# Perceiver layer: turned keys stored as 32-bit words, merged key-split operations, and context programs without loops

## The chip, the cores and the metric

The kernel runs on one core of one Trainium2 chip. The metric is the device time of one execution in microseconds. Each engine (TensorE or PE, VectorE or DVE, ScalarE or ACT, GpSimd or POOL, SyncE or SP) has an instruction stream of its own, and the streams meet only at semaphores.

## What is computed

A layer in three blocks, in float32, on 256 tokens of 256 channels: a cross-attention over 4,096 context tokens plus the 256 latents, a delta-rule block with an MLP, and a top-1 mixture of eight experts. The change lies in the first block only, in the part that makes keys and values:

```python
xn = layernorm(x, ln_x_g, ln_x_b)                # context, 4096 x 192
ln = layernorm(latents, ln_l_g, ln_l_b)          # 256 x 256
q = ln @ Wq.T
kv = jnp.concatenate([xn @ Wkv.T, ln @ Wlkv.T], axis=1)   # 4352 keys and values
k, v = (kv[..., :INNER], kv[..., INNER:])        # 4 heads of 64
qn = rmsnorm(q, qn_g) * SCALE
kn = rmsnorm(k, kn_g)
attn = jnp.einsum('bhid,bhjd->bhij', qn, kn)     # masked, softmax, then times v
```

Keys are held as two float16 numbers each, a high part and the rest (low part), so that float16 matmuls give nearly float32 products.

## The kernel before, in words

**Tiling.** The 4,352 keys are worked in 17 groups of 256 (`PAIR`), 16 of context (`NCP`) and a last one of latents (`NPAIR` is 17). A group `g` uses buffer `s = g % 2` of most tiles, and the context slots `c = g % 4` (`NSLOT`). The five engines run one software pipeline, each with a step function of its own:

- SP, `reload` and `copy_high` (lines 363 to 376): loads group g + 4 into the slot that group g leaves, and copies the finished high parts `keyB[0:64]` of group g - 3 to `keyA` by a transfer on chip.
- PE, `pe_step` (line 1436): `keys_values` for g (line 1316, 24 float32 matmuls, keys to bank s, values to bank 2 + s), `turn_keys` for g - 2 (line 1405, eight float16 transposes to bank 4 + s), `first_scores` for g - 5 (line 1413).
- DVE, `dve_step`: `raw_keys` g (L908, two operations), `ctx_stats` g + 1 (L887), `sum_squares` g (L928), `ctx_aggr` g + 1 (L892), `group_max` g - 5 (L939), `ctx_rstd` g + 1 (L899), `key_scale` g (L932, L934).
- ACT, `act_step`: `values` g (L593, two operations), `square` g (L624), `high` g - 1 (L617, two operations: float32 to float16), `value_high` g (L602), `deviation` g + 1 (L607), `key_norm` g (L628), `store_keys` g - 2 (L633: the turned keys from bank 4 + s to `keyB`, 1,024 float16 elements per partition).
- POOL, `pool_step`: `value_low` g - 1 (L495), `low` g - 1 (L484, two operations: the scaled key minus its high part), `scale_keys` g (L489).

**Order.** The order on each engine is written out by hand. POOL's `low` waits for ACT's `high`; PE's `turn_keys` waits for `low`; PE's next `keys_values` stands behind `turn_keys`; `raw_keys` waits for `keys_values`; `square` waits for `raw_keys`, `sum_squares` for `square`, `scale_keys` for `key_scale`, and `high` for `scale_keys`. Steps 0 to 6 are written out, with extra work for the queries (L514, L670, L880, L881) in steps 0 to 4. Steps 7 to 14 run in a hardware loop: two passes of four steps on PE and DVE, four passes of two steps on ACT and POOL. SP has two passes of four. Step 15 is written out again, and the latent group 16 follows with a tail of its own, after which the attention proper (L1489 onwards) begins. In a loop, addresses of `keyB`, `keyA`, `val16` and `pmax` are computed from the loop's register.

Of the kernel before, what the change touches and what calls it, by code (L numbers as in the profile page):

```python
# [16 lines left out]
P = 128  # L17
# [68 lines left out]
def perceiver_layer(nc, x, ctx, ctxT, mask, wkvT, wqT, wlkvT, woT, gates, lrw, outw, w1, w2, gateT, wi, wo,  # L86
                    rows, cols, cols_ctx, consts, levels, key_ones, out):
    with ExitStack() as stack:
# [58 lines left out]
        key16 = v(take(HEADS * 2 * NKEY, F16), "p (h o k) -> p h o k", h=HEADS, o=2)  # L147
# [204 lines left out]
        def _(sp):  # L352
            def load_ctx(g, s):
                sp.dma_start(ctxn[s], cn[bass.ds(g, 1)].rearrange("g p t c -> p (g t) c")
                             ).then_inc(sem(f"ctx_in{s}"), 16)
                load_turned(g, s)

            def load_turned(g, s):
                for half in lane:
                    sp.dma_start(ctxt[s][half], cT[bass.ds(g, 1)].rearrange("g p k n -> p (g k) n")  # L360
                                 ).then_inc(sem(f"block_in{s}"), 16)

            def reload(g, s):

                sp.wait_ge(sem("ctx_stats"), g + 1)
                sp.dma_start(ctxn[s], cn[bass.ds(g + NSLOT, 1)].rearrange("g p t c -> p (g t) c")
                             ).then_inc(sem(f"ctx_in{s}"), 16)
                sp.wait_ge(sem("kv_mm"), g + 1)
                load_turned(g + NSLOT, s)

            def copy_high(g):

                sp.wait_ge(sem("keyB_done"), 16 * (g + 1))
                sp.wait_ge(sem("keyA_in"), 16 * (g + 1))
                sp.dma_start(keyA[0:DH, :, bass.ds(g * PAIR, PAIR)], keyB[0:DH, :, bass.ds(g * PAIR, PAIR)]
                             ).then_inc(sem("keyA_in"), 16)
# [12 lines left out]
            for g in range(NSLOT):  # L389
                reload(g, g)  # L390
                if g == 3:
                    copy_high(0)
# [8 lines left out]
            with sp.Fori(1, NCP // NSLOT - 1) as it:  # L401
                for s in range(NSLOT):
                    reload(NSLOT * it + s, s)
                    copy_high(NSLOT * it + s - 3)
# [45 lines left out]
        def _(pool):  # L450
# [41 lines left out]
            def value_low(g, s):  # L492
                pool.wait_ge(sem("vhi_done"), g + 1)
                room = val16[:, bass.ds(2 * g, 2)]
                pool.tensor_tensor(room[:, :, :, VL:VL + DH], v(v32[:, s], "p t (h d) -> p t h d", h=HEADS),  # L495
                                   room[:, :, :, 0:DH], ALU.subtract).then_inc(sem("vlo_done"), 1)

            def pool_step(g, s):
                if not isinstance(g, int) or 1 <= g < NPAIR + 1:
# [16 lines left out]
            with pool.Fori(0, 4) as it:  # L516
                for k in range(2):
                    pool_step(2 * it + 7 + k, (7 + k) % 2)
            pool_step(NCP - 1, 1)
# [49 lines left out]
        def _(act):  # L569
# [17 lines left out]
            def values(g, s):  # L587
                act.wait_ge(sem("kv_mm"), g + 1)
                act.wait_ge(sem("rs_ready"), g + 1)
                if not isinstance(g, int) or g >= 2:  # L590
                    act.wait_ge(sem("vlo_done"), g - 1)
                for t in range(2):
                    ins = act.activation(v32[:, s, t], bank[2 + s][:, t * C:(t + 1) * C], ACT.Copy,  # L593
                                         scale=rs[:, s, t:t + 1])
                ins.then_inc(sem("v_done"), 1)

            def value_high(g, s):
                if isinstance(g, int) and g == NPAIR - 1:
# [3 lines left out]
                act.activation(val16[:, bass.ds(2 * g, 2), :, 0:DH], v(v32[:, s], "p t (h d) -> p t h d", h=HEADS),  # L602
                               ACT.Copy).then_inc(sem("vhi_done"), 1)
# [5 lines left out]
            def high(g, s):  # L609
                if isinstance(g, int) and g == NPAIR - 1:  # L610
# [3 lines left out]
                if not isinstance(g, int) or g >= 2:  # L614
                    act.wait_ge(sem("key_tr"), g - 1)
                for t in range(2):
                    ins = act.activation(k16[:, s, t, :, 0:DH], v(kh[:, s, t], "p (h d) -> p h d", h=HEADS), ACT.Copy)  # L617
                ins.then_inc(sem("hi_done"), 1)

            def square(g, s):  # L620
                act.wait_ge(sem("kraw"), g + 1)
                if not isinstance(g, int) or g >= 2:
                    act.wait_ge(sem("ss_ready"), g - 1)
# [7 lines left out]
            def store_keys(g, s):  # L631
                act.wait_ge(sem("key_tr"), g + 1)
                act.activation(keyB[:, :, bass.ds(g * PAIR, PAIR)],  # L633
                               v(bank[4 + s].bitcast(F16), "p (h k) -> p h k", h=HEADS), ACT.Copy
                               ).then_inc(sem("keyB_done"), 16)

            def act_step(g, s):

                def has(p, n):
                    return not isinstance(p, int) or 0 <= p < n  # L640
# [19 lines left out]
            for g in range(7):  # L660
# [12 lines left out]
            with act.Fori(0, 4) as it:  # L673
                for k in range(2):
                    act_step(2 * it + 7 + k, (7 + k) % 2)
            act_step(NCP - 1, 1)
# [109 lines left out]
        def _(dve):  # L786
# [108 lines left out]
            def ctx_rstd(g, s):  # L895
                dve.wait_ge(sem("sd_ready"), g + 1)
                if not (isinstance(g, int) and g < 2):
# [3 lines left out]
            def raw_keys(g, s):  # L901
                dve.wait_ge(sem("kv_mm"), g + 1)
                dve.wait_ge(sem("rs_ready"), g + 1)
                if not (isinstance(g, int) and g < 2):
# [31 lines left out]
            def group_max(n, i, banks, s):  # L936

                dve.wait_ge(sem("x_done"), n + 1)
                dve.tensor_reduce(pmax[:, :, bass.ds(i, 1)], v(bank[banks + s], "p (a k) -> p a k", a=2), AX.X, ALU.max  # L939
                                  ).then_inc(sem("max_done"), 1)  # L940

            def dve_step(g, s, c):

                def has(p, n):
                    return not isinstance(p, int) or 0 <= p < n
# [21 lines left out]
            for g in range(7):  # L967
# [5 lines left out]
            with dve.Fori(0, 2) as it:  # L973
                for k in range(NSLOT):
                    dve_step(NSLOT * it + 7 + k, (7 + k) % 2, (7 + k) % NSLOT)
            dve_step(NCP - 1, 1, NSLOT - 1)
# [309 lines left out]
        def _(pe):  # L1286
# [83 lines left out]
            def keys_values(g, s, c, between=None):  # L1370
                if not (isinstance(g, int) and g < 2):
# [22 lines left out]
            def turn_keys(g, s):  # L1394
                if isinstance(g, int) and g == NPAIR - 1:
# [3 lines left out]
                if not (isinstance(g, int) and g < 2):  # L1399
                    pe.wait_ge(sem("keyB_done"), 16 * (g - 1))  # L1400
                if isinstance(g, int) and g == 0:
# [7 lines left out]
            def max_scores(h, i, n, banks, s):  # L1409
                if not (isinstance(n, int) and n < 2):  # L1410
                    pe.wait_ge(sem("max_done"), n - 1)
                for a in range(2):
                    ins = pe.matmul(bank[banks + s][:, a * T:(a + 1) * T], qT_max[0:KR, h, a * P:(a + 1) * P],  # L1413
                                    keyA[0:KR, h, bass.ds(i * PAIR, PAIR)], start=True, stop=True)
                ins.then_inc(sem("x_done"), 1)

            def first_scores(g, s):
                if isinstance(g, int) and g == 0:
                    pe.wait_ge(sem("qT_ready"), 1)
                    pe.wait_ge(sem("mrow_in"), 16 * HEADS)  # L1420
                if isinstance(g, int) and g == NCP - 1:
# [14 lines left out]
            def pe_step(g, s, c):  # L1436

                def has(p, n):
                    return not isinstance(p, int) or 0 <= p < n
# [8 lines left out]
            for g in range(7):  # L1448
# [7 lines left out]
            with pe.Fori(0, 2) as it:  # L1456
                for k in range(NSLOT):
                    pe_step(NSLOT * it + 7 + k, (7 + k) % 2, (7 + k) % NSLOT)
            pe_step(NCP - 1, 1, NSLOT - 1)
# [370 lines left out]
```

## Time and profile before

| what | value |
|---|---|
| median of 3 runs | 277.54 us (277.22 to 278.54) |
| the profiled execution's own time | 278.15 us |
| its span in the trace | 276.0 us |
| key and value stage, up to the first `scores` matmul | 0 to 90.4 us |
| attention, delta rule, MLP and experts | 90.4 to 276.0 us |
| busy: PE, DVE, ACT, POOL | 90%, 62%, 58%, 48% of the span |

Times in the trace count from the span's start. In a timeline row the first number is the start, the second the time from the start of the first to the end of the last of the operations merged in that row, `x2` their number, and a bracket names what ended an idle time before the row. An operation's successor on the same engine can start before its recorded end, so what one operation takes of its engine is read from start to start.

### The profile page before, as it was taken

Reading aid. Unit: us, or ns where it says so; the run is one execution under the profiler, and the core shown is the slowest. Engines: PE = TensorE matmul, PEld = TensorE weight load, DVE = VectorE, ACT = ScalarE, POOL = GpSimd, SP = SyncE. Lnnn points to the kernel's source line nnn. Section 1 sums busy time; section 2 is a strip of 40 time slices with the busy share of each in tenths; the row PEclk is TensorE's granted clock in tenths of the full one; section 3 lists DMA queues with packets and bytes.
Section 4 is the critical chain, followed back from the end, with each engine's and each line's share of the span. In section 5 each row is a group of like instructions: output and inputs, shape, how many; then the busy total and the mean of one; then the engine's idle time right before and its main releaser. Section 6 shows DMA issues by size and latency. Waiting matters only on the chain.

```text
span 276.0 us, 6393 instructions
## 1 busy us (share of the span) xinstructions
PE 247.7 (90%) x2329; PEld 188.3 (68%) x2329; DVE 169.9 (62%) x486; ACT 159.4 (58%) x312; POOL 131.3 (48%) x133
## 2 busy tenths in 40 slices
PE   7897789999997899999998978998789999999984
PEld 5675577777785688998887756787557734555552
DVE  3858588878878888898863246567357537222102
ACT  1156989999987799999999930211010323233211
POOL 2106899998974477878988833440022300000000
PEclk9999999999999999999999999999999999999999
DMA  6998967775221997450904629950000004087501
GB/s 119 219 215 170 251 168 187 199 193 126 39 42 25 289 392 318 141 188 7 316 7 132 194 66 373 411 236 4 0 0 2 0 2 152 7 299 269 189 0 38
DMA packets 35062, 41.28 MB, mean 150 GB/s; under 512 B 2904, under 2 KB 31320, under 8 KB 34904
## 3 DMA queue, kind: packets, MB, share of 16 engines
q1 hardware_dynamic: 34168, 40.26, 48.8%
q10 hardware_dynamic: 868, 0.66, 1.1%
q8 instruction: 17, 0.28, 0.4%
q14 instruction: 9, 0.07, 0.1%
HBM read 38.53 MB, written 0.26 MB: 141 GB/s over the span
## 4 chain that ended last, share of the span: by engine, by line
PE 46%; DVE 14%; ACT 12%; POOL 8%; issue 7%; DMA 1%; POOLq 0%; DVEq 0%; ACTq 0%
PE banks L1309 8%; PE banks L1741 7%; PE banks L1702 5%; ACT S L696 4%; POOL S L484 4%; PE banks L1515 4%; PE banks L1413 4%; PE banks L1489 3%; PE banks L1490 3%; POOL R L495 3%; PE banks L1323 3%; ACT banks L704 2%; PE banks L1518 2%; DVE S L939 1%; ACT S L624 1%
## 5 line engine op out<-in xcount | busy, mean ns | idle before, releaser
L532 POOL TENSOR_TENSOR S<-S 128x768 f16<-128x768 f32 (+1 forms) x34 | 54.8, 1614 | 15.0 <-ACT S L700 15.0
L939 DVE TENSOR_REDUCE S<-banks 128x2 f32<-128x512 f32 (+1 forms) x68 | 46.0, 683 | 3.1 <-PE banks L1413 1.6
L696 ACT ACTIVATE S<-banks 128x1024 f16<-128x1024 f32 x34 | 35.3, 1038 | 3.7 <-PE banks L1490 3.2
L1489 PE MATMUL banks<-S,R 66*128 66x256 f16 x136 | 32.0, 272 | 2.4 <-DVE S L1037 1.5
L1490 PE MATMUL banks<-S,R 128*128 128x256 f16 x136 | 32.1, 273 | 0.0
L1515 PE MATMUL banks<-R,S 128*128 128x129 f16 x272 | 28.2, 220 | 1.5 <-POOL S L532 1.0
L1309 PE MATMUL banks<-S 128*128 128x256 f32 (+3 forms) x112 | 25.6, 374 | 4.0 <-DVE S L1082 1.9
L700 ACT ACTIVATE S<-banks 128x768 f32<-128x768 f32 (+1 forms) x34 | 27.4, 807 | 0.0
L1518 PE MATMUL banks<-R,S 128*128 128x65 f16 x272 | 27.2, 192 | 0.0
L1413 PE MATMUL banks<-R,S 66*128 66x256 f16 (+1 forms) x134 | 25.3, 272 | 1.2 <-DMA R<-R 1.1
L1515 PEld LDWEIGHTS banks<-R,S 128*128 128x128 f16 x272 | 24.1, 97 | 3.1 <-POOL S L532 1.5
L1037 DVE TENSOR_TENSOR S<-banks,S 128x256 f16<-128x256 f32 (+1 forms) x34 | 14.9, 440 | 17.1 <-ACT banks L704 12.6
L1309 PEld LDWEIGHTS banks<-S 128*128 128x128 f32 (+1 forms) x112 | 18.4, 176 | 9.2 <-ACT S L584 3.5
L484 POOL TENSOR_TENSOR S<-S 128x256 f16<-128x256 f32 x32 | 20.8, 671 | 7.7 <-ACT S L617 7.5
L1518 PEld LDWEIGHTS banks<-R,S 128*128 128x128 f16 x272 | 24.0, 97 | 0.3
L1316 PE MATMUL banks<-S 64*128 64x256 f32 x192 | 23.2, 386 | 1.1 <-DMA S<-in_ctxT_dram 1.1
L463 POOL TENSOR_TENSOR rstd<-var_eps,mhalf 128x2 f32<-128x2 f32 x7 | 5.5, 795 | 39.2 <-DVE var_eps L813 33.1
L584 ACT ACTIVATE S<-banks 128x256 f32<-128x256 f32 (+2 forms) x7 | 2.8, 399 | 35.3 <-PE banks L1297 23.5
L1316 PEld LDWEIGHTS banks<-S 64*128 64x128 f32 x192 | 17.9, 187 | 4.7 <-DVE S L862 1.5
L495 POOL TENSOR_TENSOR R<-S,R 128x512 f16<-128x512 f32 (+1 forms) x17 | 19.2, 1127 | 3.8 <-DVE R L994 2.7
L489 POOL TENSOR_TENSOR S<-S,small 128x512 f32<-128x512 f32 x16 | 16.7, 1044 | 6.6 <-DVE small L934 6.6
L1323 PE MATMUL banks<-ones,id 128*128 128x256 f16 x154 | 18.6, 273 | 0.0
(222 smaller groups left out, 504.3 us busy)
## 6 DMA issues: line engine op xcount, KB each, us to landing
R<-in_wo_dram SPq DMA_DIRECT2D x11, 1024.0 KB, 5.9
R<-in_wi_dram SPq DMA_DIRECT2D x6, 1024.0 KB, 12.1
wi_res<-in_wi_dram SPq DMA_DIRECT2D x5, 1024.0 KB, 11.6
S<-in_ctxT_dram SPq DMA_DIRECT2D x16, 192.0 KB, 4.3
R<-R SPq DMA_DIRECT2D x16, 128.0 KB, 2.5
S<-in_ctx_dram SPq DMA_DIRECT2D x8, 192.0 KB, 5.5
R<-in_ctxT_dram SPq DMA_DIRECT2D x8, 192.0 KB, 3.6
wi_res<-in_ctxT_dram SPq DMA_DIRECT2D x8, 192.0 KB, 4.6
```

Of the source, the lines that this page charges most:

```text
L484: ins = pool.tensor_tensor(k16[:, s, t, :, DH:2 * DH], a, k16[:, s, t, :, 0:DH], ALU.subtract)
L495: pool.tensor_tensor(room[:, :, :, VL:VL + DH], v(v32[:, s], "p t (h d) -> p t h d", h=HEADS), room[:, :, :, 0:DH], ALU.subtract).then_inc ...
L532: pool.tensor_tensor(p_lo[:, k % PV_RING, 0:n], prob[:, k % PROB_RING, 0:n], p_hi[:, k % PV_RING, 0:n], ALU.subtract).then_inc(sem("plo0_d ...
L696: act.activation(p_hi[:, k % PV_RING], both, ACT.Exp, scale=1.0 / (RANGE * RANGE)).then_inc(sem("exp_high"), 1)
L939: dve.tensor_reduce(pmax[:, :, bass.ds(i, 1)], v(bank[banks + s], "p (a k) -> p a k", a=2), AX.X, ALU.max).then_inc(sem("max_done"), 1)
L1309: ins = pe.matmul(dst, lhsT[k], rhs[k], start=k == 0, stop=k == n - 1)
L1316: ins = pe.matmul(dst[l], stationary[half, k], moving[half, k], start=k == 0, stop=k == NCK - 1)
L1413: ins = pe.matmul(bank[banks + s][:, a * T:(a + 1) * T], qT_max[0:KR, h, a * P:(a + 1) * P], keyA[0:KR, h, bass.ds(i * PAIR, PAIR)], start ...
L1489: pe.matmul(into[:, t * T:(t + 1) * T], keyA[0:KR, h, at], qT_exp[0:KR, h], start=True, stop=False)
L1490: ins = pe.matmul(into[:, t * T:(t + 1) * T], keyB[:, h, at], qT_hh[:, h], start=False, stop=True)
L1515: pe.matmul(bank[4 + h % 2][:, a * VD:a * VD + VL + DH], p_hi[:, s, at], values[:, 0:VL + DH], start=i == 0 and t == 0 and a == 0, stop=la ...
L1518: ins = pe.matmul(bank[4 + h % 2][:, a * VD:a * VD + VL], p_lo[:, s, at], values[:, 0:VL], start=False, stop=last, skip_group_check=True)
```

## The change

`keyB` gets a second view, `keyB_words`, in which two neighbouring float16 keys are one float32 word. `store_keys` copies 512 float32 words from the bank in place of 1,024 float16 elements: the same bytes to the same place. `high` on ACT and `low` on POOL become one operation of 512 elements in place of two of 256. All hardware loops of the context stage (SP, POOL, ACT, DVE, PE) are written out, so that each address is a constant. The order of the work on each engine and all waits stay the same. The tail's `last_low` on DVE (two operations) is not touched.

```diff
-        key16 = v(take(HEADS * 2 * NKEY, F16), "p (h o k) -> p h o k", h=HEADS, o=2)
+        key_room = take(HEADS * NKEY)
+        key16 = v(key_room.bitcast(F16), "p (h o k) -> p h o k", h=HEADS, o=2)
+        keyB_words = v(key_room, "p (h o k) -> p h o k", h=HEADS, o=2)[:, :, 1]
...
             def low(g, s):
                 pool.wait_ge(sem("hi_done"), g + 1)
-                for t in range(2):
-                    a = v(kh[:, s, t], "p (h d) -> p h d", h=HEADS)
-                    ins = pool.tensor_tensor(k16[:, s, t, :, DH:2 * DH], a, k16[:, s, t, :, 0:DH], ALU.subtract)
-                ins.then_inc(sem("lo_done"), 1)
+                pool.tensor_tensor(k16[:, s, :, :, DH:2 * DH], v(kh[:, s], "p t (h d) -> p t h d", h=HEADS),
+                                   k16[:, s, :, :, 0:DH], ALU.subtract).then_inc(sem("lo_done"), 1)
...
             def high(g, s):
...
-                for t in range(2):
-                    ins = act.activation(k16[:, s, t, :, 0:DH], v(kh[:, s, t], "p (h d) -> p h d", h=HEADS), ACT.Copy)
-                ins.then_inc(sem("hi_done"), 1)
+                act.activation(k16[:, s, :, :, 0:DH], v(kh[:, s], "p t (h d) -> p t h d", h=HEADS), ACT.Copy
+                               ).then_inc(sem("hi_done"), 1)
...
             def store_keys(g, s):
                 act.wait_ge(sem("key_tr"), g + 1)
-                act.activation(keyB[:, :, bass.ds(g * PAIR, PAIR)],
-                               v(bank[4 + s].bitcast(F16), "p (h k) -> p h k", h=HEADS), ACT.Copy
+                act.activation(keyB_words[:, :, g * P:(g + 1) * P], v(bank[4 + s], "p (h k) -> p h k", h=HEADS), ACT.Copy
                                ).then_inc(sem("keyB_done"), 16)
...
-            for g in range(7):
+            for g in range(NCP):
                 act_step(g, g % 2)
...
-            with act.Fori(0, 4) as it:
-                for k in range(2):
-                    act_step(2 * it + 7 + k, (7 + k) % 2)
-            act_step(NCP - 1, 1)
...
-            for g in range(7):
+            for g in range(NCP):
                 if g == 0:
                     keys_values(0, 0, 0, latents_turned)
                     latent_queries()
                 else:
                     pe_step(g, g % 2, g % NSLOT)
                 if g == 4:
                     turn_q()
-            with pe.Fori(0, 2) as it:
-                for k in range(NSLOT):
-                    pe_step(NSLOT * it + 7 + k, (7 + k) % 2, (7 + k) % NSLOT)
-            pe_step(NCP - 1, 1, NSLOT - 1)
```

POOL, DVE and SP lose their loops in the same way.

## Rows read from the trace of the kernel before

**Rows 1.** One stretch: length, busy PE, PEld, DVE, ACT, POOL, clock, DMA share, GB/s
```profile
43.05:80.27 37.22, 36.07 (x331) 28.50 (x332) 31.13 (x106) 36.58 (x90) 34.13 (x41) 1.00 0.52 132
```
**Rows 2.** Timeline of ACT without a pause, among it one whole step (g = 3)
```profile
28.18 0.72 ACT L617 ACTIVATE S<-S 128x256 f16<-128x256 f32 x2 [0.88 <-POOL S L489]
...
31.47 0.82 ACT L593 ACTIVATE S<-banks,small 128x256 f32<-128x256 f32 x2
...
32.70 0.72 ACT L617 ACTIVATE S<-S 128x256 f16<-128x256 f32 x2
33.31 0.62 ACT L602 ACTIVATE R<-S 128x512 f16<-128x512 f32 x1
33.83 0.29 ACT L607 ACTIVATE small<-small,eps_c 128x2 f32<-128x2 f32 x1
...
34.12 1.01 ACT L633 ACTIVATE R<-banks 128x1024 f16<-128x1024 f16 x1
35.02 0.84 ACT L593 ACTIVATE S<-banks,small 128x256 f32<-128x256 f32 x2
```
**Rows 3.** Timeline of POOL: an early step, and steps of the loop
```profile
28.11 1.13 POOL L495 TENSOR_TENSOR R<-S,R 128x512 f16<-128x512 f32 x1
29.19 1.30 POOL L484 TENSOR_TENSOR S<-S 128x256 f16<-128x256 f32 x2
...
61.40 1.04 POOL L489 TENSOR_TENSOR S<-S,small 128x512 f32<-128x512 f32 x1
...
65.63 1.04 POOL L489 TENSOR_TENSOR S<-S,small 128x512 f32<-128x512 f32 x1
...
69.18 1.04 POOL L489 TENSOR_TENSOR S<-S,small 128x512 f32<-128x512 f32 x1
...
72.96 1.04 POOL L489 TENSOR_TENSOR S<-S,small 128x512 f32<-128x512 f32 x1
73.96 1.13 POOL L495 TENSOR_TENSOR R<-S,R 128x512 f32 x1
75.24 1.30 POOL L484 TENSOR_TENSOR S<-S 128x256 f16<-128x256 f32 x2 [0.15 <-ACT S L617]
```
**Rows 4.** Timeline of DVE: steps 4 to 6, and the end of the loop
```profile
37.72 0.17 DVE L899 RECIPROCAL small<-small 128x2 f32<-128x2 f32 x1 [0.40 <-ACT small L607]
...
39.54 0.88 DVE L908 SCALAR_TENSOR_TENSOR S<-banks,small,S 128x256 f32<-128x256 f32 x2
...
41.18 0.69 DVE L928 TENSOR_REDUCE small<-S 128x8 f32<-128x512 f32 x1 [0.24 <-ACT S L624]
...
42.77 0.20 DVE L934 RECIPROCAL small<-small 128x8 f32<-128x8 f32 x1
42.99 0.88 DVE L908 SCALAR_TENSOR_TENSOR S<-banks,small,S 128x256 f32<-128x256 f32 x2
...
72.67 0.20 DVE L934 RECIPROCAL small<-small 128x8 f32<-128x8 f32 x1
...
76.79 0.88 DVE L908 SCALAR_TENSOR_TENSOR S<-banks,small,S 128x256 f32<-128x256 f32 x2 [0.35 <-PE banks L1316]
```
**Rows 5.** Timeline of PE in step 14
```profile
73.11 0.62 PE L1405 MATMUL banks<-id,S 128*128 128x128 f16 x8
73.56 0.38 PE L1413 MATMUL banks<-R,S 66*128 x2
73.88 2.86 PE L1316 MATMUL banks<-S,wi_res 64*128 64x256 f32 x24
76.67 0.62 PE L1405 MATMUL banks<-id,S 128*128 128x128 f16 x8
```
**Rows 6.** Timeline of DVE in the tail
```profile
86.64 0.69 DVE L939 TENSOR_REDUCE S<-banks 128x2 f32<-128x512 f32 x1 [0.17 <-PE banks L1413]
```
**Rows 7.** DMA queue of instruction fetches: packets, MB, share of 16 engines' span
```profile
q8 instruction: 17, 0.28, 0.4%
```
**Rows 8.** Chain that ended last: the copy of the last high parts
```profile
83.72 2.45 DMA R<-R
```

More of the change, by code:

```diff
@@ L388, in _ @@
                 load_ctx(g, g)
[L389 to L392, printed above, removed]
+            for g in range(NCP - NSLOT):
+                reload(g, g % NSLOT)
+                if g >= 3:
+                    copy_high(g - 3)
                 if g == 1:
@@ L498, in pool_step @@
             def pool_step(g, s):
-                if not isinstance(g, int) or 1 <= g < NPAIR + 1:
+                if 1 <= g < NPAIR + 1:
                     value_low(g - 1, 1 - s)
@@ L589, in values @@
                 act.wait_ge(sem("rs_ready"), g + 1)
-                if not isinstance(g, int) or g >= 2:
+                if g >= 2:
                     act.wait_ge(sem("vlo_done"), g - 1)
@@ L597, in value_high @@
             def value_high(g, s):
-                if isinstance(g, int) and g == NPAIR - 1:
+                if g == NPAIR - 1:
                     act.wait_ge(sem("vl_done"), 2)
@@ L609, in high @@
             def high(g, s):
-                if isinstance(g, int) and g == NPAIR - 1:
+                if g == NPAIR - 1:
                     act.wait_ge(sem("last_khat"), 1)
@@ L639, in has @@
                 def has(p, n):
-                    return not isinstance(p, int) or 0 <= p < n
+                    return 0 <= p < n
                 if has(g, NCP):
@@ L896, in ctx_rstd @@
                 dve.wait_ge(sem("sd_ready"), g + 1)
-                if not (isinstance(g, int) and g < 2):
+                if g >= 2:
                     dve.wait_ge(sem("v_done"), g - 1)
@@ L903, in raw_keys @@
                 dve.wait_ge(sem("rs_ready"), g + 1)
-                if not (isinstance(g, int) and g < 2):
+                if g >= 2:
                     dve.wait_ge(sem("khat"), g - 1)
@@ L944, in has @@
                 def has(p, n):
-                    return not isinstance(p, int) or 0 <= p < n
+                    return 0 <= p < n
                 if has(g, NCP):
@@ L966, in _ @@
             dve.wait_ge(sem("bw_done"), 1)
-            for g in range(7):
+            for g in range(NCP):
                 dve_step(g, g % 2, g % NSLOT)
@@ L1370, in keys_values @@
             def keys_values(g, s, c, between=None):
-                if not (isinstance(g, int) and g < 2):
+                if g >= 2:
                     pe.wait_ge(sem("kraw"), g - 1)
@@ L1394, in turn_keys @@
             def turn_keys(g, s):
-                if isinstance(g, int) and g == NPAIR - 1:
+                if g == NPAIR - 1:
                     pe.wait_ge(sem("last_lo"), 1)
@@ L1398, in turn_keys @@
                     pe.wait_ge(sem("lo_done"), g + 1)
-                if not (isinstance(g, int) and g < 2):
+                if g >= 2:
                     pe.wait_ge(sem("keyB_done"), 16 * (g - 1))
-                if isinstance(g, int) and g == 0:
+                if g == 0:
                     pe.wait_ge(sem("q_scaled"), 1)
@@ L1409, in max_scores @@
             def max_scores(h, i, n, banks, s):
-                if not (isinstance(n, int) and n < 2):
+                if n >= 2:
                     pe.wait_ge(sem("max_done"), n - 1)
@@ L1413, in max_scores @@
                     ins = pe.matmul(bank[banks + s][:, a * T:(a + 1) * T], qT_max[0:KR, h, a * P:(a + 1) * P],
[L1414 removed]
+                                    keyA[0:KR, h, i * PAIR:(i + 1) * PAIR], start=True, stop=True)
                 ins.then_inc(sem("x_done"), 1)
             def first_scores(g, s):
[L1418 removed]
+                if g == 0:
                     pe.wait_ge(sem("qT_ready"), 1)
                     pe.wait_ge(sem("mrow_in"), 16 * HEADS)
[L1421 removed]
+                if g == NCP - 1:
                     pe.wait_ge(sem("keyA_late"), 1)
@@ L1438, in has @@
                 def has(p, n):
-                    return not isinstance(p, int) or 0 <= p < n
+                    return 0 <= p < n
                 if has(g, NPAIR):
@@ L1447, in _ @@
             pe.wait_ge(sem("wprep_done"), 1)
-            for g in range(7):
+            for g in range(NCP):
                 if g == 0:
```

30 lines of the change are left out of this document (9 added, 21 removed).

## The prediction

> **What bounds the kernel now.** The window view by stretches comes first. From 43.05 to 80.27 us (L489 of group 5 to L489 of group 15, ten steps of the pipeline) ACT is busy 36.58 of 37.22 us and PE 36.07, POOL 34.13, DVE 31.13, at full TensorE clock [rows 1]. PE's busy share is no proof, since its ends are modelled, so the timelines decide. ACT's shows what a step takes when nothing is waited for: from one L593 to the next 35.02 - 31.47 = 3.55 us [rows 2]. POOL in the loop goes from L489 (72.96) to L495 (73.96) to L484 (75.24); the 1.28 us between the last two hold a wait of 0.15 for ACT's L617 [rows 3], where an early step without that wait took 29.19 - 28.11 = 1.08 [rows 3]. So POOL would be done in about 3.3 us, and waits for ACT. PE's transposes in turn follow POOL's L484: 76.67 against 75.24 + 1.30 [rows 3, 5]. The fast steps of the loop take 3.56 us (73.11 to 76.67, [rows 5]), which is ACT's 3.55: **ACT sets the pace**, with POOL and PE close behind. But the ten groups took 37.22 us [rows 1], 3.72 each. The excess of 10 x 0.16 = 1.6 us lies in single steps: by POOL's L489 one took 4.23 (61.40 to 65.63), the next 3.55, the next 3.78 (69.18 to 72.96) [rows 3]. Every second step is long, as ACT and POOL turn back after two, and the longest is where PE, DVE and SP turn back too, after four.
>
> **The change, part by part.** I count three stretches, by L489 of POOL: the queries' steps (up to 43.05), the steady steps (to 80.27) and the tail (to the first scores at 90.4).
>
> *Prices.* `store_keys` now takes 0.90 us of ACT (35.02 - 34.12) for 1,024 elements. ACT's nearest operation of 512 elements is L602, 33.83 - 33.31 = 0.52 [rows 2]. If the price goes by elements, the store falls by 0.38; if it goes by bytes, by nothing: these are the ends. I take 0.38, since the 512 elements of L602 against 256 of L617 (0.61 / 2 = 0.305, rows 2) show ACT's time growing with elements, on one and the same float32 input. `high` falls from 0.61 (33.31 - 32.70) to L602's 0.52, the same kind of copy into the same kind of gapped float16 tile: 0.09. `low` falls from 1.30 to L495's 1.13, also a float32 minus its float16 part [rows 3]: 0.17. Its ends are 0 and, by the 0.09 of ACT's like merge, little above 0.17. ACT's step becomes 3.55 - 0.38 - 0.09 = 3.08, POOL's 3.3 - 0.17 = 3.15.
>
> *What is late next.* Not those engines, but two rings. The first is DVE with ACT: L908, then ACT's square, then L928 (which sat idle 0.24 for it although ACT answered at once), on to L934 and the next L908. Where DVE waited for nothing else it took 42.99 - 39.54 = 3.45 us [rows 4], and the change touches none of it. The second goes over three groups: L908 to L934 3.23 (42.77 - 39.54, rows 4); to POOL's L489 0.29 (72.96 - 72.67, rows 3, 4); L495 1.00 later [rows 3]; L484 1.08 later [rows 3]; PE's transposes 1.43 later before (76.67 - 75.24), now 1.43 - 0.17 = 1.26; the matmuls of the group after next behind them 0.77 (73.88 - 73.11, rows 5); and L908 of that group 2.91 after their start (76.79 - 73.88, rows 4, 5). Together 3.23 + 0.29 + 1.00 + 1.08 + 1.26 + 0.77 + 2.91 = 10.54, for three groups: **3.51 us each**. That is above 3.45 and is what I take. Ends: 3.45 (the first ring alone) and 3.56 (as the fast steps now).
>
> *Steady stretch.* Ten groups at 3.51 are 35.1 in place of 37.22: 2.1 us less (1.6 to 2.7). In it is the loops' excess of 1.6, taken as gone with the loops; of the pace alone come 0.5.
>
> *Queries' stretch.* From 28.18 on ACT works without a pause until DVE's L899 at 37.72, which waited for it [rows 2, 4]. That piece of ACT holds two `store_keys` (0.76) and three `high` (0.27), and ACT's own start at 28.18 waited for POOL's L489 [rows 2], which comes one `low` and one `high` earlier (0.26). Together 1.29. DVE, whose ring allows no step under 3.45, lets most of it through. I take 1.1; ends 0.4 (if the context's transfers or the query copies hold it) and 1.3.
>
> *Tail.* DVE sets the order here with its reductions and subtractions, and only the wait of 0.17 before L939 [rows 6] and 0.09 of the last `high` can go: 0.25. The copy of 2.45 us [rows 8] starts 0.38 earlier, and PE, its user, then finds DVE late. Ends 0 and 0.8 (two stores at 0.38 if DVE holds nothing up).
>
> *Loops and DMA.* The transfers, their sizes and their order on SP stay; each slot is loaded four groups ahead, some 14 us before use, and a pace quicker by 0.21 (3.72 to 3.51) takes 0.8 us of that. The written-out programs are longer, and I cost their fetches at nothing, since the straight steps before and after the loop, fetched in the same way, run at 3.55 [rows 2]; what they cost if they come late is the last rival.
>
> *After 90.38* nothing is changed, and all of it follows on the first scores, so the gain passes to the end.
>
> Sum: 1.1 + 2.1 + 0.25 = 3.45 us. Against the profiled execution's own 278.15 that is 274.7. It ran 0.6 above the median of the runs, so for the median I say 277.54 - 3.45 = **274.1 us**. With all ends low the gain is 0.4 + 1.6 + 0 = 2.0 (275.5), with all high 1.3 + 2.7 + 0.8 = 4.8 (272.7).
>
> **The loops, row and rule.** Straight steps and fast loop steps take the same 3.55 [rows 2, 3]; what is long are the steps where an engine turns back. The sum takes the whole 1.6 us as the loops'. Were it the work of semaphores that happen to come late there, it would stay, and the time would be 277.54 - (3.45 - 1.6) = 275.7. The Trainium skill (Runtime: NRT & Kernel Launch, Instruction fetch mechanics) says that a taken branch whose target lies outside the fetched window waits for a fetch of its target; by that rule the excess goes with the branches and the time is the 274.1 above. No row here shows such a fetch.
>
> **The rivals.**
> 1. *PE holds the pace.* PE goes from the start of L1316 to the transposes in 2.79 (76.67 - 73.88) of 3.56 [rows 5]. If that is PE's own time and not the wait for POOL, the pace stays 3.56: 35.6 for ten groups, 1.6 gained there. For it: PE is busy 36.07 of 37.22. Against: the transposes always come just behind POOL. 277.54 - 1.1 - 1.6 - 0.25 = 274.6.
> 2. *The store goes by bytes.* The same 2,048 bytes per partition are written, and the store stays at 0.90. ACT's step is 3.46, still under the ring's 3.51; the queries' stretch loses 0.76. The time is 277.54 - 0.35 - 2.1 - 0.2 = 274.9.
> 3. *The change hardly tells.* The long steps are not the loops' but come from one late wait that travels round, and the merged operations take as long as two. Then of the steady stretch 0.5 is left and of the queries' 0.5: 276.5.
> 4. *Slower: fetches of the longer programs come late.* 17 packets fetch 0.28 MB [rows 7], 16 KB each. PE's program grows by four groups of 34 matmuls with their weight loads, 272 instructions, one packet more; the other engines by about one fetch each: five in all. A fetch that comes late costs what a small transfer does, 2.45 us [rows 8]. Place: steps 7 to 15, beside the context's transfers. It decides from two exposed fetches on (4.9 against the gain of 3.45); three give 277.54 - 3.45 + 7.35 = 281.4. Against: steps 0 to 6 are straight code of the same density, and ACT runs through them without a pause [rows 2]. The same page of the Trainium skill says that crossing from one block to the next in straight code is mostly hidden; by that this rival costs nothing.
>
> **How the numbers follow.** The forecast has 0.6, PE's pace 0.12, the store by bytes 0.12, hardly telling 0.1, late fetches 0.06. A difference of 0.5% (1.39 us) is about what can be told from none; the lines are at 276.15 and 278.93. The forecast and rivals 1 and 2 lie below it, with a little of the third: faster 0.85; same 0.10; slower 0.05. The range takes in the ends of the sum and of rivals 1 and 2: 272.6 to 276.1, which leaves out rivals 3 and 4 and some 0.02 below.
>
> **What the profile after should show.** L633 as one operation of 128x512 float32 at 0.57 to 0.62 us (rival 2: 1.0), L617 17 times at about 0.62, L484 16 times at about 1.13. L489 of groups 5 and 15 about 35 us apart, all steps between them alike at 3.45 to 3.55 with no 3.78 or 4.2 among them; ACT with idle time of 0.4 us in each step, and L484 no more waiting for it. L489 of step 5 at about 41.9, of step 15 at about 77, the first scores at about 86.9. The forecast is wrong if the steps stay at 3.7, if idle time put down to "issue" grows on any engine, or if the time from the first scores to the end is not the same 185.6 us.

## The result, and the profile after

The changed kernel takes 274.44 us (median of 4 runs, 274.16 to 275.66) against 278.04 (4 runs, 277.22 to 278.62): ratio 0.987, with a 95% interval of 0.982 to 0.992, which leaves out 1. The profiled execution took 274.25 us, with a span of 272.4.

The page of the kernel after, busy time of each engine:

```profile
span 272.4 us, 6153 instructions
## 1 busy us (share of the span) xinstructions
PE 246.5 (91%) x2329; PEld 188.0 (69%) x2329; DVE 169.3 (62%) x486; ACT 152.7 (56%) x295; POOL 129.1 (47%) x117
```

ACT lost 6.7 us of work and POOL 2.2; the span lost 3.6. The groups of instructions from 18 to 90 us give the prices (L608 is `high`, L624 `store_keys`, L480 `low`, L594 `value_high`). The store of the kernel before, then ACT and POOL of the kernel after:

```profile
L633 ACT ACTIVATE R<-banks 128x1024 f16<-128x1024 f16 (+1 forms) x17 | 17.1, 1006 | 1.1 <-PE banks L1405 1.1
```
```profile
L608 ACT ACTIVATE S<-S 128x512 f16<-128x512 f32 x17 | 10.5, 616 | 1.6 <-DVE S L964 0.9 <-POOL S L485 0.7
...
L594 ACT ACTIVATE R<-S 128x512 f16<-128x512 f32 x16 | 9.9, 616 | 0.3 <-DVE S L909 0.3
L624 ACT ACTIVATE R<-banks 128x512 f32<-128x512 f32 x17 | 9.8, 577 | 2.0 <-PE banks L1387 2.0
```
```profile
L480 POOL TENSOR_TENSOR S<-S 128x512 f16<-128x512 f32 x16 | 18.5, 1155 | 4.6 <-ACT S L608 4.0
```

They are the ones forecast: the store goes by elements, 577 ns for 512 words where 1,024 elements took 1,006, and the merged operations cost what their models L602 and L495 cost. The same stretch of ten steps as in [rows 1], from the scaling of group 5 to that of group 15, in the window view of the kernel after:

```profile
40.74:76.09 35.35, 35.35 (x330) 28.14 (x331) 30.96 (x106) 32.98 (x79) 32.78 (x31) 1.00 0.62 148
```

ACT, which filled the stretch before, is idle for 2.4 of 35.35 us, and **PE has no idle time left**. Its timeline, start and duration first, shows every step alike, 3.56 to 3.57 us, with 2.79 from the matmuls to the next transposes, just as in [rows 5]:

```profile
47.78 0.62 PE L1387 MATMUL banks<-id,S 128*128 128x128 f16 x8
48.23 0.38 PE L1395 MATMUL banks<-R,S 66*128 66x256 f16 x2
48.55 2.86 PE L1298 MATMUL banks<-S 64*128 64x256 f32 x24
51.34 0.62 PE L1387 MATMUL banks<-id,S 128*128 128x128 f16 x8
...
52.11 2.86 PE L1298 MATMUL banks<-S,R 64*128 64x256 f32 x24
```

Where the time went, by stretches. "Head" ends with POOL's first scaling, "queries" with that of group 5, "ten steps" with that of group 15, "tail" with the first `scores` matmul:

| us | head | queries | ten steps | tail | rest |
|---|---|---|---|---|---|
| before | 20.40 | 22.65 | 37.22 | 10.11 | 185.6 |
| after | 19.13 | 21.61 | 35.35 | 10.32 | 186.0 |
| difference | -1.27 | -1.04 | -1.87 | +0.21 | +0.4 |
| forecast | 0 | -1.1 | -2.1 | -0.25 | 0 |

Not forecast were a head, which the change does not touch, that is 1.3 us shorter, and a tail and a rest that gained nothing.

### The profile page after: what moved, and what is told of

Its sections match the earlier page's. It is cut to its first block, busy times and chain, and to the rows that moved or that the text cites. A ratio compares the mean times of both kernels' runs of the same rounds, so it can differ in the third digit from the quotient of the medians.

```text
span 272.4 us, 6153 instructions
## 1 busy us (share of the span) xinstructions
PE 246.5 (91%) x2329; PEld 188.0 (69%) x2329; DVE 169.3 (62%) x486; ACT 152.7 (56%) x295; POOL 129.1 (47%) x117
## 4 chain that ended last, share of the span: by engine, by line
PE 63%; DVE 14%; ACT 10%; POOL 5%; issue 5%; DMA 2%; SPq 1%; DVEq 0%; POOLq 0%
PE banks L1298 12%; PE banks L1291 10%; PE banks L1719 7%; PE banks L1680 5%; PE banks L1395 5%; ACT S L682 4%; PE banks L1493 4%; PE banks L1467 3%; PE banks L1468 3%; PE banks L1305 3%; PE banks L1387 3%; ACT banks L690 2%; PE banks L1496 2%; DMA small<-in_cols_ctx_dram 2%; DVE S L925 1%
## 5 line engine op out<-in xcount | busy, mean ns | idle before, releaser
L925 DVE TENSOR_REDUCE S<-banks 128x2 f32<-128x512 f32 x68 | 45.8, 683 | 3.6 <-PE banks L1395 2.0
L1395 PE MATMUL banks<-R,S 66*128 66x256 f16 x134 | 25.4, 272 | 1.8 <-DMA R<-R 1.5
L491 POOL TENSOR_TENSOR R<-S,R 128x512 f16<-128x512 f32 x17 | 19.1, 1126 | 4.2 <-DVE R L976 2.7
L485 POOL TENSOR_TENSOR S<-S,small 128x512 f32<-128x512 f32 x16 | 16.7, 1043 | 8.5 <-DVE small L920 8.3
L480 POOL TENSOR_TENSOR S<-S 128x512 f16<-128x512 f32 x16 | 18.5, 1155 | 4.6 <-ACT S L608 4.0
L1305 PE MATMUL banks<-ones,id 128*128 128x256 f16 x154 | 18.6, 272 | 0.0
```

What stands on the lines that cost most here:

```text
L925: dve.tensor_reduce(pmax[:, :, i:i + 1], v(bank[banks + s], "p (a k) -> p a k", a=2), AX.X, ALU.max).then_inc(sem("max_done"), 1)
L1305: pe.matmul(spare[:, 0:2 * P], id16[:], ones[:].bitcast(F16), start=True, stop=True)
```

## The experiments

All numbers of stretches are from one profiled execution each, and in all fourteen the granted clock of the ten steps was 1.00. In the kernels without loops the scaling on POOL is L485 or L487, in those with loops L489.

**The two kernels again.** No edit. The question was the head.

> The kernel before, looked at once more. The profile after showed the first L489 of POOL 1.27 us earlier than before (19.13 against 20.40), in a part of the program that the change does not touch. Theory of arrival: the start of the kernel scatters with the landing of the first transfers (the gains' rows by DMA, context by DMA), so this second look has its first L489 anywhere from 19.0 to 20.6 us. Rival: something in the longer programs starts the kernel quicker, then it is 20.4 again, within 0.2. From L489 of group 5 to that of group 15 both say 37.2 us.

> The changed kernel, looked at once more. Theory of arrival: the first L485 of POOL lies anywhere from 19.0 to 20.6 us; rival (the programs start quicker): 19.1 again, within 0.2. From L485 of group 5 to that of group 15 both say 35.35 us, and the steps of 3.56 us again.

> The kernel before, looked at a third time, on another occasion, for the 1.2 us at the head. The first two looks had the first L489 of POOL at 20.40 and 20.65, the changed kernel had it at 19.13 and 19.27, the variants anywhere from 19.07 to 20.42. If the landing of the first transfers scatters from occasion to occasion, this look can have it as early as 19.1 to 20.0; if the early start belongs to the changed program, it is 20.2 or more once again. The ten steady steps take 37.2 us either way, since they are not a matter of chance.

Measured, head / queries / ten steps / tail: the kernel before 20.65 / 22.66 / 37.22 / 10.09 and, the third time, 19.37 / 22.64 / 37.21 / 10.11; the changed one 19.27 / 21.61 / 36.13 / 9.68. The head of one and the same program moves by 1.3 us; the view of waits up to 18 us names the reason. In the first profile of the kernel before it has (waited in all, times, longest):

```profile
PE banks L1316 <- DMA S<-in_ctxT_dram: 1.1, 1, 1.1
DVE wi_res L858 <- DMA rowv<-in_rows_dram: 1.1, 1, 1.1
```

In its third profile, as in the changed kernel's two, neither wait is there; pe_longer, a variant of the changed kernel, has both again (0.8 and 0.6) and a head of 19.72. **So the landing of the first transfers moves the head of one and the same program by as much as the 1.27 us, and one pair of profiles cannot give it to the change.** That the change has no part in it is not shown: of all fourteen profiles the eight with the short store and both merged operations have a head of 19.07 to 19.93, and of the other six only this third one of the kernel before (19.37) lies under 20.06. Why the landing differs was not found. The other stretches repeat to 0.02 us for the kernel before. The changed kernel's ten steps did not repeat (36.13, not 35.35): its first step was 4.32, as PE waited for the copy of high parts in step 5 (PE's timeline in that profile). Its tail was 0.64 shorter than in the first profile, which had a late copy of its own there (see the tail below).

```profile
38.47 0.38 PE L1395 MATMUL banks<-R,S 66*128 66x256 f16 x2 [0.62 <-DMA R<-R]
```

**Loops written out, operations as before.**

The changed kernel, with `low`, `high` and the store as they were:

```diff
-                pool.tensor_tensor(k16[:, s, :, :, DH:2 * DH], v(kh[:, s], "p t (h d) -> p t h d", h=HEADS),
+                for t in range(2):
+                    a = v(kh[:, s, t], "p (h d) -> p h d", h=HEADS)
+                    ins = pool.tensor_tensor(k16[:, s, t, :, DH:2 * DH], a, k16[:, s, t, :, 0:DH], ALU.subtract)
...
-                act.activation(k16[:, s, :, :, 0:DH], v(kh[:, s], "p t (h d) -> p t h d", h=HEADS), ACT.Copy
+                for t in range(2):
+                    ins = act.activation(k16[:, s, t, :, 0:DH], v(kh[:, s, t], "p (h d) -> p h d", h=HEADS), ACT.Copy)
...
-                act.activation(keyB_words[:, :, g * P:(g + 1) * P], v(bank[4 + s], "p (h k) -> p h k", h=HEADS), ACT.Copy
+                act.activation(keyB[:, :, g * PAIR:(g + 1) * PAIR],
+                               v(bank[4 + s].bitcast(F16), "p (h k) -> p h k", h=HEADS), ACT.Copy
```

> The loops written out, but high and low in two operations each and the store of 1,024 float16 elements as before. Theory of the prediction (the 1.6 us of long steps belongs to the loops, ACT's 3.55 is the pace): all steps 3.55, L489 of group 5 to group 15 in 35.6 us, the kernel 1.6 us faster. Rival theory (the alternating steps of 3.56 and 3.78 are one ring over two groups: L908, ACT's square, high, POOL's low, PE's transposes and matmuls, L908 two groups on, 7.34 us in all; only the one step of 4.23 is a loop's turn): steps still alternate or all take 3.67, the stretch takes 36.7 us, the kernel is about 0.5 us faster.

Ratio to the kernel before 0.997 (0.994 to 0.999), 0.9 us. Queries 22.64, ten steps 36.28. The step of 4.23 is gone, but the alternation is not: 3.56, 3.70, 3.56, 3.70. PE's timeline in it:

```profile
47.10 2.86 PE L1302 MATMUL banks<-S 64*128 64x256 f32 x24
50.03 0.62 PE L1391 MATMUL banks<-id,S 128*128 128x128 f16 x8
...
50.80 2.86 PE L1302 MATMUL banks<-S 64*128 64x256 f32 x24
53.60 0.62 PE L1391 MATMUL banks<-id,S 128*128 128x128 f16 x8
```

From matmuls to transposes it is 2.93, then 2.80. An alternation of two steps in straight code cannot come from a loop's turn. It is a ring over two groups, which the timelines of the kernel before show for groups 13 to 15, on DVE, on ACT and on POOL:

```profile
69.44 0.88 DVE L908 SCALAR_TENSOR_TENSOR S<-banks,small,S 128x256 f32<-128x256 f32 x2 [0.34 <-PE banks L1316]
```
```profile
70.35 0.63 ACT L624 ACTIVATE S<-S 128x512 f32<-128x512 f32 x1
70.89 0.71 ACT L617 ACTIVATE S<-S 128x256 f16<-128x256 f32 x2
```
```profile
71.67 1.30 POOL L484 TENSOR_TENSOR S<-S 128x256 f16<-128x256 f32 x2 [0.37 <-ACT S L617]
```

`raw_keys` of group 13 (69.44) lets ACT square it (70.35), and behind the square stands `high` of group 12 (70.89); POOL's `low` waits for that (71.67), PE's transposes for `low` (73.11), the matmuls of group 15 stand behind the transposes (73.88, [rows 5]), and `raw_keys` of group 15 follows at 76.79 [rows 4]: 0.91 + 0.54 + 0.78 + 1.44 + 0.77 + 2.91 = 7.35 us for two groups, and 3.56 + 3.78 is 7.34. Without loops the two steps give 7.26, so the loops held 0.08 of each turn of the ring. The one longest step, where all engines turn back, was 0.45 over the long steps beside it (4.23 against 3.78), and the first long one 0.10 (3.88). The ring theory had expected 0.5 us and 36.7; the loops were worth 0.94 in the ten steps. Both theories missed the size, the prediction's (1.6) by more.

ACT was busy for 36.19 of the 36.28 us here, so its own pace is a rival for these steps. The kernel split_undone below answers it: with the short store ACT has 2.8 us to spare, and two steps still take 7.26.

**Operations merged, loops kept.**

The kernel before, with the merged `low` and `high` of the change as they stand in its diff, and the store by words at the loop's computed address:

```diff
-                act.activation(keyB[:, :, bass.ds(g * PAIR, PAIR)],
-                               v(bank[4 + s].bitcast(F16), "p (h k) -> p h k", h=HEADS), ACT.Copy
+                act.activation(keyB_words[:, :, bass.ds(g * P, P)], v(bank[4 + s], "p (h k) -> p h k", h=HEADS), ACT.Copy
```

> The merged high and low and the store of 512 words, with the loops kept. Theory of the prediction: the long steps at the loops' turns stay, so ten groups take 35.1 + 1.6 = 36.7 us, and the kernel is 1.1 + 0.5 + 0.25 = 1.85 us faster. Rival theory of the two-group ring: it shortens to 7.13 us with the merged operations, 3.56 a step, the alternation goes though the loops stay, only one step is longer by about 0.6: 36.2 us for ten groups, and with 1.1 us of the queries' steps the kernel is about 2.1 us faster.

Ratio 0.992 (0.989 to 0.995), 2.3 us. Queries 21.63, the whole gain of that stretch. Ten steps 36.89, with steps of 4.66 and 4.01 among them, the first of which waited on PE for a copy of high parts (PE's timeline):

```profile
49.29 0.39 PE L1411 MATMUL banks<-R,S 66*128 x2 [0.79 <-DMA R<-R]
```

The steps before it ran 3.53, 3.74 and 3.40, then came 3.57, the 4.01, which is again 0.45 over 3.56, and 3.52 to 3.58. Behind the late copy the alternation is gone with the loops still there, as the ring theory said. The stretch's sum tells little by itself, since the late copy took 1.1 us of it; without that and the 0.45 it would be 35.34, an estimate that meets the changed kernel's 35.35.

**The store undone, and the split undone.** Each puts one part back into the changed kernel: store_undone has the third of the edits shown for loops_only, split_undone the first two. The store's:

```diff
-                act.activation(keyB_words[:, :, g * P:(g + 1) * P], v(bank[4 + s], "p (h k) -> p h k", h=HEADS), ACT.Copy
+                act.activation(keyB[:, :, g * PAIR:(g + 1) * PAIR],
+                               v(bank[4 + s].bitcast(F16), "p (h k) -> p h k", h=HEADS), ACT.Copy
```

> The changed kernel with the store of 1,024 float16 elements again (0.9 us of ACT where 512 words take 0.47). Theory of the two-group ring (L894 of DVE, square and high on ACT, low on POOL, transposes and matmuls on PE, L894 two groups on, 7.13 us): the store lies in none of its legs, ACT's step is 3.46, still under 3.56, so the ten steady steps stay at 35.4 to 35.6 us, and only the queries' steps lose, 0.7 us: the kernel is 0.7 to 0.9 us slower than the changed one. Rival (the store is what made the pace): the steady steps go up by some tenths each, over 36.5 us in all. Head: the first L485 at 19.1 if the merged operations go with the early start, at 20.4 if the words do.

> The changed kernel with high and low in two operations each again, the store of 512 words kept. Theory of the two-group ring: two legs grow, 0.09 and 0.12 us, to 7.34, a step of 3.67 on the average, ten of them in 36.7 us less what PE's own 3.56 hides, so 36.3 to 36.7; the queries' steps lose 0.3; the kernel is 1.2 to 1.6 us slower than the changed one. Rival (the prediction's ring over three groups, or PE's own pace alone): 35.4 to 35.8 us for ten groups. Head: the first L487 at 20.4 if the merged operations go with the early start, at 19.1 if the words do.

With the long store: queries 22.25 (0.64 more), ten steps 35.28 (none more); ratio to the kernel before 0.993 (0.990 to 0.997). With the split operations: queries 22.03 (0.42 more), ten steps 36.29 (0.94 more), every step but the last (3.60) 3.63 or 3.64; ratio 0.992 (0.989 to 0.995). **The 32-bit store is worth 0.64 us in the queries' steps and nothing in the steady ones; the merged operations are worth 0.42 and 0.94.** The heads were 20.31 and 20.42 and spoke for neither part.

**Which of the two sets the pace after: PE or the ring.** With the merged operations the same legs are 7.13 us (`raw_keys` 47.89, square 48.80, `high` 49.34, `low` 50.03, transposes 51.34, matmuls 52.11, `raw_keys` 55.02), which is twice 3.56 as well. Four kernels pull the two apart. half_low takes half of POOL's `low` away (the other half is set to zero once, at the start):

```diff
-                pool.tensor_tensor(k16[:, s, :, :, DH:2 * DH], v(kh[:, s], "p t (h d) -> p t h d", h=HEADS),
-                                   k16[:, s, :, :, 0:DH], ALU.subtract).then_inc(sem("lo_done"), 1)
+                pool.tensor_tensor(k16[:, s, 0, :, DH:2 * DH], v(kh[:, s, 0], "p (h d) -> p h d", h=HEADS),
+                                   k16[:, s, 0, :, 0:DH], ALU.subtract).then_inc(sem("lo_done"), 1)
```

pe_longer adds three spare matmuls to a step of PE, behind the transposes and ahead of the two matmuls of `first_scores`, and filler one, between the float32 matmuls and the transposes:

```diff
+                if g >= 2:
+                    pe.wait_ge(sem("max_done"), g - 1)
+                if g < NCP - 5:
+                    keep_clock(3, bank[6 + s])
```
```diff
+                if has(g - 5, NPAIR):
+                    if g >= 7:
+                        pe.wait_ge(sem("max_done"), g - 6)
+                        keep_clock(1, bank[7 - s])
```

pe_shorter leaves one matmul out of a step (of the two in `max_scores`, for groups 2 to 10):

```diff
-                for a in range(2):
+                for a in range(1 if h == 0 and 2 <= n <= 10 else 2):
```

> The changed kernel with POOL's low for the first 128 keys of each context group only (0.67 us in place of 1.15); the low parts of the others are set to zero once at the start, so half of the context keys have only their high part. The two-group ring loses 0.48 and would be 6.65, 3.33 a step. If PE has a pace of its own of 3.56 (24 matmuls in 2.79, eight transposes and two scores in 0.77), the steps stay at 3.56 and the transposes start a good 0.5 us after low has ended. If the ring alone made the pace, the steps fall to DVE's 3.45 and ten take 34.5 us.

> The changed kernel with three spare float16 matmuls of 256 columns, 0.33 us, ahead of each first_scores of groups 0 to 10, so in steps 5 to 15. If PE's own pace of 3.56 sets the step, a step takes 3.56 + 0.33 = 3.89 us. If the two-group ring alone sets it and PE has slack, the ring becomes 7.13 + 0.33 = 7.46, 3.73 a step.

> The changed kernel with one spare float16 matmul of 256 columns (0.11 us) between the 24 float32 matmuls and the transposes, in steps 7 to 15. If there is an idle 0.2 us to fill, steps stay at 3.56. If not, each takes 3.67, and the steady stretch is about 1 us longer (36.3 us).

> The changed kernel with one matmul of two left out in first_scores of groups 2 to 10 (steps 7 to 15), so that for these groups the second half of the queries takes old maxima in head 0. If PE's own 3.56 is the pace and nothing else stands at the same value, steps 7 to 14 fall by 0.11 to 3.45, where DVE's ring of 3.45 stands too, and the stretch loses 0.9 us (34.5). If the two-group ring (7.13 us) were the pace, its leg on PE would lose the 0.11 once in two steps: 3.51 each, 34.9 us.

| | matmuls to transposes | step | ten steps | whole time, one run | mean clock |
|---|---|---|---|---|---|
| changed kernel | 2.79 | 3.56 | 35.35 | 274.25 | 0.998 |
| half_low | 2.79 | 3.56 | 35.06 | 273.60 | 0.998 |
| pe_longer | 2.79 | 3.89 | 38.62 | 280.80 | 0.986 |
| filler | 2.79 + 0.12 | 3.67 | 36.23 | 274.44 | 1.000 |
| pe_shorter | 2.80 | 3.46 | 34.54 | 276.90 | 0.988 |

The whole times do not follow the steps: pe_shorter's steps are the shortest, and it took 2.5 us more than filler. The window view from the first `scores` to the end, which none of these edits touches, shows where, first for pe_shorter, then for filler (length first, granted clock third from the end):

```profile
84.92:275.10 190.18, 171.83 (x1640) 129.00 (x1640) 102.09 (x269) 91.26 (x153) 70.79 (x52) 0.98 0.42 145
86.66:272.70 186.04, 168.41 (x1640) 126.63 (x1640) 102.11 (x269) 91.25 (x153) 70.70 (x52) 1.00 0.43 148
```

The granted clock fell there in some executions and not in others (0.76 from 164 to 170 us of pe_shorter), which goes with 4.1 us here. So the variants are compared by their stretches.

In half_low POOL is done long before PE comes; POOL's `low` ends at 50.07 + 0.67 = 50.74, and the transposes start at 51.38, exactly where PE's own step puts them (timelines of POOL and of PE):

```profile
50.07 0.67 POOL L482 TENSOR_TENSOR S<-S 128x256 f16<-128x256 f32 x1
```
```profile
48.58 2.86 PE L1300 MATMUL banks<-S 64*128 64x256 f32 x24
51.38 0.62 PE L1389 MATMUL banks<-id,S 128*128 128x128 f16 x8
```

Each matmul put into PE's step appears in full, and one taken out comes back in full, down to 3.46. PE's own step of 3.56 is the pace. Half_low's 35.06 comes from POOL's scalings at first following each other by 3.40 and 3.42, while PE's transposes (40.68, 44.25, 47.81) already stand 3.56 apart. The ring without PE's hold would be 7.26 less 0.09 and 0.14 (1.30 to 1.16 of `low`), 7.03, 3.52 a step, an estimate. With pe_shorter's missing matmul it would be 3.46, as PE's step is, so pe_shorter does not part the two; half_low and pe_longer (3.89, where the ring gave 3.73) do.

**Scores ahead of the transposes.**

```diff
-                if has(g - 2, NPAIR):
-                    turn_keys(g - 2, s)
                 if has(g - 5, NPAIR):
                     first_scores(g - 5, 1 - s)
+                if has(g - 2, NPAIR):
+                    turn_keys(g - 2, s)
```

> The changed kernel with one thing moved: in each step PE runs first_scores of group g - 5 ahead of turn_keys of group g - 2, not behind it. If the 0.2 us between the end of the 24 float32 matmuls (12 pairs at 0.216) and the transposes is idle time that other matmuls can fill, PE's step falls from 3.56 to 3.34 and DVE's ring of 3.45 sets the pace: ten groups in 34.5 us, 0.8 us less in all. If PE's step is a sum whatever the order, 3.56 stays, ten groups in 35.35, and the time is the changed kernel's.

Steps of 3.56 again, ten in 35.51 with a first one of 3.70 in which a copy came late; ratio to the kernel before 0.991 (0.987 to 0.995). PE's step is a sum whatever the order, as its timeline shows:

```profile
48.13 0.39 PE L1395 MATMUL banks<-R,S 66*128 66x256 f16 x2
48.36 0.61 PE L1387 MATMUL banks<-id,S 128*128 128x128 f16 x8
48.90 2.86 PE L1298 MATMUL banks<-S 64*128 64x256 f32 x24
51.69 0.39 PE L1395 MATMUL banks<-R,S 66*128 66x256 f16 x2
```

The 2.79 thus belongs to the 24 float32 matmuls themselves: neither the scores nor filler's spare matmul fits in beside them. No variant with its work complete has shorter ten steps than the changed kernel, but for store_undone's 35.28 against 35.35.

## Why the prediction was right, and where not

**The time.** 274.1 forecast, 274.44 measured, inside the range. But the sum of 3.45 us met 3.6 partly by luck: in the profiled pair 1.27 came from the head, and the stretches that the change touches, with all behind them, gave 1.04 + 1.87 - 0.21 - 0.37 = 2.3 us (the second profile of the changed kernel, against the first profile of the old one, gives 1.04 + 1.09 + 0.43 - 0.4 = 2.2). Each of these two profiles of the changed kernel has one late copy in it, 0.64 us in the tail of the first and 0.76 in step 5 of the second. Without them the stretches would give 1.04 + 1.87 + 0.43 - 0.37 = 3.0, an estimate over both. How much of the head belongs to the change is open. The ratio of scores_first (2.4 us) does not speak for the smaller value: eight of its twelve executions had a mean clock of 0.985 to 0.994 and spans of 273.8 to 275.9 us. The other four had 271.9 to 273.7, against a middle span of 276.0 for the 14 executions of the kernel before that ran beside it at 0.997 or above.

**Prices.** Right: 577 ns for the store, 0.52 from start to start of `high` (49.34 to 49.86 in ACT's timeline), `low` 1.155 against 1.13. The store, 1,006 ns before, fell by 429 where the prediction had 0.38 us. Rival 2, the store by bytes, is refuted by its row.

**Queries' stretch.** Right in sum, 1.04 against 1.1, and in its parts: 0.64 for the store and 0.42 for the merged operations by the two kernels that undo them.

**What is late next: the step that failed.** The ring over three groups of 3.51 us was not the bound. Rival 1 was right, given 0.12: PE's 2.79 from the matmuls to the transposes is its own time, so the step cannot fall under 3.56, and that took 10 x 0.05 = 0.5 us from the steady stretch. The stretch missed by only 0.23, as its last step, which ends at the scaling of group 15, took 3.31, a gain that the prediction had no term for. "The transposes always come just behind POOL" was true and misled: both stood within 0.02 us of each other by chance. Where PE did wait, it began 0.14 behind the end of `low` (71.67 + 1.30 to 73.11); in the changed kernel that point is 50.03 + 1.15 + 0.14 = 51.32, and PE's own is 51.34. The ring over three groups left out that `high` stands behind the next group's square on ACT, which makes the ring one over two groups.

**The long steps.** The prediction gave all 1.6 us of them to the turns of the loops. loops_only removed 0.94. The rest was the two-group ring of 7.26 us, over PE's 2 x 3.56, and it went with the merged `high` and `low`. "Every second step is long, as ACT and POOL turn back after two" took a coincidence of periods for a cause. So "ACT sets the pace" was also only half the truth: the store, ACT's longest operation, could be undone at no cost in these steps. The rule that a taken branch waits for a fetch where its target lies outside the fetched window (the Trainium skill, Runtime: NRT & Kernel Launch, Instruction fetch mechanics) may stand behind the one turn of 0.45 us; no run here separated a fetch from the turn's other instructions.

**Tail.** Forecast -0.25, measured +0.21 and, in the second profile, -0.43. The two profiles are alike up to DVE's first maximum, 4.42 us behind the scaling of group 15; then PE waited for a copy of high parts, 0.64 longer in the first. PE's timelines, first profile, then second:

```profile
82.39 0.39 PE L1395 MATMUL banks<-R,S 66*128 66x256 f16 x2 [1.48 <-DMA R<-R]
```
```profile
82.67 0.39 PE L1395 MATMUL banks<-R,S 66*128 66x256 f16 x2 [0.84 <-DMA R<-R]
```

SP issues a copy only when the one before it has landed, and in the first profile one took 3.9 us from its issue to the next (SP's timeline), where most copies that followed at once took 2.5:

```profile
76.02 0.59 SPq L377 DMA_DIRECT2D R<-R  x1
...
79.94 0.59 SPq L377 DMA_DIRECT2D R<-R  x1
```

So the tail itself gained 0.43, more than forecast: 0.16 of it lies in DVE's last two maxima (1.44 to 1.28), whose matmuls had waited 0.30 for the last store, a term that the prediction left out. The late copy was the thing to name; filler and pe_shorter, without one there, have tails of 9.67 and 9.68. Why a copy lands late was not tried; the three profiles of the kernel before have none. Ahead of this wait the chain of the kernel after runs over PE:

```profile
77.90 1.75 PE banks L1305 x16
79.65 0.61 PE banks L1387 x8
```

L1305 is `keep_clock`, 16 spare matmuls that fill a wait. The transposes behind them waited 0.26 us for POOL before and do not now. The spare matmuls still cost next to nothing, as the transposes start 0.06 behind the end of POOL's `low` in both kernels (82.50 + 1.30 to 83.86, and 78.42 + 1.16 to 79.64 in PE's timeline):

```profile
78.42 1.16 POOL L480 TENSOR_TENSOR S<-S 128x512 f16<-128x512 f32 x1 [1.29 <-ACT S L608]
```

**The rest.** "After 90.38 nothing is changed" missed 0.35 us, and the prediction itself had named another length than 185.6 us as a sign against it. All of it arises at one place, where DVE waits for POOL's power of the delta block's variance. DVE's timelines, first of the kernel before, then of the one after:

```profile
169.46 0.88 DVE L822 SCALAR_TENSOR_TENSOR S<-S,rstd,rowv 128x256 f32<-128x256 f32 x2 [0.27 <-POOL rstd L463]
```
```profile
165.84 0.88 DVE L808 SCALAR_TENSOR_TENSOR S<-S,rstd,rowv 128x256 f32<-128x256 f32 x2 [0.62 <-POOL rstd L461]
```

The wait was 0.62 or 0.63 in all profiles of programs without loops and 0.27 in the four at programs with loops (the kernel before three times, ops_only), with the same instructions around it. It goes with the written-out programs; how was not tried. In ops_only another wait, of DVE for ACT, was 0.48 longer, so its rest came to 186.05 all the same.

**Late fetches.** Rival 4 did not come: it counted five more packets, q8 fetched 19 in place of 17 and q14 ten in place of nine, and no steady step of the changed kernel is longer than 3.57 but the one with the late copy.

## What to carry to other kernels

Before calling one engine the pace, follow the ring of waits with each engine's order in it over as many groups as there are buffers; an alternation of step lengths with the period of the buffers is the sign of such a ring, even where a loop has the same period. When an engine starts "just behind" another in every step, compare its own start-to-start times in steps with and without a wait: if they are the same, it is at its own limit. Spare matmuls that keep the clock up are free only while a wait covers them, so recount them when the work before them gets shorter: here the 0.26 us to spare is gone. When a wait gets shorter, look for what now comes last in some executions only, as the copies did here, and compare stretches at one clock rather than whole times of single runs.

## What the runs showed of the hardware

- The 14 profiled executions have the same work at the start (half_low has two small operations more) and had their first scaling anywhere from 19.07 to 20.65 us, one and the same program at 19.37 and at 20.65, with waits of 1.1 us or more for each of two transfers in its two late profiles and none for them in the early one.
- The copy of high parts, the same bytes each time, took 2.5 us from issue to the next issue in most cases where one followed at once, and 3.9 us in one; a copy of 3.45 us stands in the chain of ops_only.
- With the same work from the first `scores` on, pe_shorter took 190.18 us at a granted clock of 0.98, filler 186.04 at 1.00.
- 512 float32 words from PSUM to SBUF took ACT 577 ns, the same bytes as 1,024 float16 elements 1,006: ACT paid by the element, not by the byte.
- Loops with computed addresses made a ring of two steps 0.08 us longer (7.34 against 7.26).
- 24 float32 matmuls of 64 rows and 256 columns, in two row halves, kept PE from its next float16 work for 2.79 or 2.80 us in the changed kernel, half_low, pe_longer, pe_shorter and scores_first, whatever came next; one spare matmul behind them (filler) came on top, with 0.12.
